# Two heads per group normalised on GpSimd in layer 1, two FFN clips moved ahead of a LayerNorm, and uneven last tiles

**Profile.** How to read it: one execution, slowest core, us unless ns; L and a number is a source line. 1 busy time by engine, 2 the same in 40 slices (tenths; PEclk the granted TensorE clock), 3 DMA queues, 4 the chain that set the end, 5 groups by cost and what they waited for, 6 DMA issues and landing times.

```text
span 379.4 us, 5155 instructions; the slowest of 8 cores (376.9 to 379.4 us)
## 1 busy us (share of the span) xinstructions
PE 367.3 (97%) x1861; PEld 302.6 (80%) x1861; DVE 298.3 (79%) x450; ACT 249.9 (66%) x425; POOL 67.8 (18%) x50
## 2 busy tenths in 40 slices
PE   7899999999999999999999999999988999999995
PEld 6687777887778787878787878988967997887774
DVE  1658647649877798989898989796799979889785
ACT  2626523254684889798898795962573888898941
POOL 1003114000301010101181435831711000000000
PEclk9899999999999999999999999999999999999999
DMA  7992723367951995989997667875910995956001
GB/s 176 282 340 80 250 82 105 111 229 182 308 172 18 335 292 175 279 221 315 268 318 190 228 159 244 218 202 171 287 40 0 232 294 182 220 184 212 0 1 50
DMA packets 23082, 72.57 MB, mean 191 GB/s; under 512 B 2640, under 2 KB 4000, under 8 KB 23056
## 3 DMA queue, kind: packets, MB, share of 16 engines
q1 hardware_dynamic: 23056, 72.24, 63.8%
HBM read 71.77 MB, written 0.46 MB: 190 GB/s over the span
## 4 chain that ended last, share of the span: by engine, by line
PE 76%; DVE 10%; ACT 8%; DMA 2%; issue 1%; POOL 1%; SPq 0%; DVEq 0%; ACTq 0%
PE bank L675 16%; PE bank L676 16%; PE bank L677 16%; PE bank L855 5%; PE bank L686 4%; PE bank L682 4%; PE bank L683 4%; PE bank L875 3%; PE bank L872 2%; DVE w_lo L1121 2%; PE bank L873 2%; ACT probs L1068 2%; DMA c_raw<-ctxT 2%; ACT probs L1072 2%; DVE wf_lo_values L1139 1%
## 5 line engine op out<-in xcount | busy, mean ns | idle before, releaser
L1121 DVE TENSOR_TENSOR w_lo<-w_raw,w_hi 128x1024 fp32r<-128x1024 f32 (+3 forms) x128 | 140.0, 1128 | 22.0 <-ACT w_hi L1018 17.6
L1018 ACT ACTIVATE w_hi<-w_raw 128x1024 fp32r<-128x1024 f32 (+3 forms) x127 | 121.3, 989 | 27.6 <-DMA w_raw<-wq 9.7
L675 PE MATMUL bank<-w_hi,xT 128*112 128x512 f32 (+1 forms) x148 | 55.7, 376 | 0.0
L677 PE MATMUL bank<-w_hi,xT 128*112 128x512 f32 (+1 forms) x148 | 55.6, 376 | 0.0
L676 PE MATMUL bank<-w_lo,xT 128*112 128x512 f32 (+1 forms) x144 | 54.0, 375 | 0.0
L675 PE MATMUL bank<-w_hi,cT 128*125 128x512 f32 (+1 forms) x120 | 47.4, 395 | 2.7 <-DVE w_lo L1121 2.7
L676 PE MATMUL bank<-w_lo,cT 128*125 128x512 f32 (+1 forms) x120 | 46.7, 389 | 0.0
L677 PE MATMUL bank<-w_hi,cT 128*125 128x512 f32 (+1 forms) x120 | 46.5, 388 | 0.0
L1068 ACT ACTIVATE probs<-bank,nmax 112x487 f32<-112x487 f32 x48 | 31.4, 667 | 5.3 <-DVE nmax L1272 5.0
L665 POOL TENSOR_SCALAR probs<-probs,rinv 112x487 f32<-112x487 f32 x12 | 8.3, 689 | 129.5 <-DVE rinv L1277 129.5
L677 PEld LDWEIGHTS bank<-w_hi,xT 128*112 128x112 f32 x148 | 25.8, 174 | 5.8
(11 more groups left out here) (173 smaller groups left out, 690.2 us busy)
## 6 DMA issues: line engine op xcount, KB each, us to landing
w_raw<-wo SPq DMA_DIRECT2D x44, 512.0 KB, 6.9
w_raw<-wq SPq DMA_DIRECT2D x32, 512.0 KB, 7.0
w_raw<-wq SPq DMA_DIRECT2D x16, 384.0 KB, 6.9
w_raw<-wv SPq DMA_DIRECT2D x8, 512.0 KB, 5.9
w_raw<-wf SPq DMA_DIRECT2D x8, 512.0 KB, 5.9
w_raw<-wk SPq DMA_DIRECT2D x7, 512.0 KB, 11.6
w_raw<-wv SPq DMA_DIRECT2D x8, 384.0 KB, 4.7
wf_raw_values<-wf SPq DMA_DIRECT2D x5, 512.0 KB, 6.4
```

The lines of the kernel that those rows point to most:

```text
L675: pe.matmul(out, stat[0], mov[0], start=start, stop=False)
L677: return pe.matmul(out, stat[1], mov[0], start=False, stop=stop)
L1018: act.activation(high_of(slab)[:, begun:], raw_of(slab)[:, begun:], ACT.Copy).then_inc(w_high, 1)
L1121: return dve.tensor_tensor(out, raw, f32(high), ALU.subtract)
```

**Starting point.**

| what | value |
|---|---|
| time, median of 3 | 380.4 us (379.9 to 380.65) |
| profiled execution: time, span of its slowest core | 381.31 us, 379.4 us |
| TensorE busy | 367.3 us, 97% |
| VectorE, ScalarE, GpSimd busy | 298.3, 249.9, 67.8 us |
| chain that ended last: PE, DVE, ACT | 76%, 10%, 8% |
| GpSimd normalisation of a head (L665) | 12 times, mean 689 ns |
| GpSimd clip of a slab (L641) | 7 times, 3.70 to 6.73 us |
| TensorE's transposes of the FFN's x (L735) | begin at 269.18 us |
| last add (L1318, 384, 384 and 256 columns) | begins at 375.25 us, 1.53 us in all |

**Task.**

```python
x = x + tanh(g_xattn[0]) * L0_xattn(layernorm(x), ctx)   # 32 heads of 128, 8 KV heads, q and k RMS-normed
x = x + tanh(g_ffn[0])   * L0_ffn(layernorm(x), weight)  # FP8-style scale and clip, 1024 x 1024
x = x + tanh(g_xattn[1]) * L1_xattn(layernorm(x), ctx)   # 16 heads of 96, 4 KV heads
x = x + tanh(g_ffn[1])   * L1_ffn(layernorm(x), ...)     # 8 routed low-rank experts, rank 16

# attention, per KV head: a group of 4 query heads
scores = einsum("bkgqd,bksd->bkgqs", q, k) * scale
attn   = softmax(scores)
out    = einsum("bkgqs,bksd->bkgqd", attn, v)

# L0_ffn
x_scale = 448 / max(max|x|, eps);  w_scale = 448 / max(max|w|, eps)
out = clip(x * x_scale, -448, 448) @ clip(w * w_scale, -448, 448) / (x_scale * w_scale)
```

**Change tried.** In layer 1 GpSimd normalises heads 0 and 2 of each group and ScalarE heads 1 and 3; layer 0 keeps head 0 on GpSimd. The sixth and seventh FFN clip stand ahead of the LayerNorm in the schedule, and GpSimd no longer waits for x before them. The last product, add and store go by tiles of 512, 384 and 128 columns. The places at which slabs are split are listed anew.

```diff
-UP_COLS = (slice(0, 384), slice(384, 768), slice(768, HID))
+UP_COLS = (slice(0, 512), slice(512, 896), slice(896, HID))
...
-NORMED_ON_ACT = (1, 2, 3)
+NORMED_ON_ACT = ((1, 2, 3), (1, 3))
...
-        for h in NORMED_ON_ACT:
+        for h in NORMED_ON_ACT[n]:
             put("NM", n, g, h)
...
     final_output(L0, range(2, G))
+    put("WP", 5)
+    put("WP", 6)
     put("LN", 1)
     put("XN", 1)
-    for k in range(5, KS - 1):
-        put("WP", k)
...
-HIGHS_AT = (3, 3, 5, 7, ...)
+HIGHS_AT = (3, 4, 5, 7, ...)
-LOWS_AT = (3, 3, 6, 7, ...)
+LOWS_AT = (3, 4, 6, 6, ...)
 CLIPS_AT = (
-    412,
+    403,
 )
...
-    pool_at = {e: i + 1 for i, e in enumerate(e for e in steps if e[0] == "SM" and e[3] not in NORMED_ON_ACT)}
+    pool_at = {e: i + 1 for i, e in enumerate(e for e in steps if e[0] == "SM" and e[3] not in NORMED_ON_ACT[e[1]])}
...
                     if at[e] == 1:
                         pool.wait_ge(most_chain, 6)
-                    if e[1] == 5:
-                        pool.wait_ge(x_spread, 2)
                     wait_loaded(pool, slab)
...
-                    if h not in NORMED_ON_ACT:
+                    if h not in NORMED_ON_ACT[n]:
                         pool.wait_ge(inverted, (at[e] + 1) // 2)
...
-                        if t == 0 and h in NORMED_ON_ACT:
+                        if t == 0 and h in NORMED_ON_ACT[n]:
                             pe.wait_ge(p_normed_act, at["NM", n, g, h])
```

**Predicted.** TensorE, busy for 97% of the span, was taken as the bound, so only stalls could be given back; FFN likeliest +0.4, layer 1 -1.2, last tiles about 0, together -0.8 us: 379.6 us, range 378.0 to 381.6.

**Outcome.** The kernel now needs 1.7% more time.

The changed kernel takes 386.48 us, the median of 6 runs (385.29 to 388.05), against 380.52 us of the kernel before, measured beside it: a ratio of 1.0167 (95% interval 1.0152 to 1.0182), about 6 us slower. The changed kernel's time is also outside the range that was given.

A forecast was written before the change was run, and what follows sets the result against it.

The forecast's parts named there:

- Layer 1: Layer 1's four attention groups: ScalarE normalises two heads instead of three, GpSimd the third; -0.7 to -2 us, likeliest -1.2.
- GpSimd's time for the third head: Layer 1's groups: GpSimd normalises the third head in 0.69 us, or about 1.2 where VectorE's splits slow it.
- The gain: Layer 1: each group saves at most 0.65 us of ScalarE's time; over four groups -0.7 to -2 us, likeliest -1.2.
- The clips ahead of the LayerNorm: FFN of layer 0: GpSimd clips the sixth and seventh slab before the rstd; -0.3 to +1.2 us, likeliest +0.4.
- the steps up to the stall: FFN of layer 0: clips end at 267.3 to 269, rstd starts 3.4 to 5 us later, TensorE stalls 1.6 to 3.1.
- the old wait of 1.28 us: FFN of layer 0: TensorE's 1.28 us wait for the low parts at 278.73 goes.
- the strongest way to the other side: FFN: clips slowed to 5 us each, late rstd costs TensorE 3 us, attention gives 1 back; ends at 382.2 us.
- The last tiles: End of the kernel: first product ends 0.17 us later, last add and store are shorter; about 0.

**Why the prediction was wrong.**

The forecast was 379.6 us, 0.8 us less than before. The change takes 6.0 us more (386.48 against 380.52 us), and the main cause is layer 1: with layer 1 alone changed the kernel takes 384.90 against 379.98 us (ratio 1.0132), with the rest alone changed 383.37 us (1.0084). Within layer 1 most of the loss is the new places of the splits, 383.40 us by themselves. The two parts don't add up to the whole, 4.9 and 3.4 us against 6.0, because the time is that of the slowest core, and in each execution the second loss is large on one to three cores only.

The traces show it by stages. Each stage runs from VectorE's variance of one LayerNorm to that of the next; the value is the median of the eight cores of the profiled execution, us, with the lowest and highest:

| stage | before | changed | layer 1 as before, the rest changed | only layer 1 changed | only the new places in layer 1 |
|---|---|---|---|---|---|
| layer 0's attention | 240.9 (239.8 to 241.9) | 242.2 (240.8 to 242.9) | 242.2 (241.5 to 243.7) | 240.5 (240.0 to 242.1) | 240.9 (240.1 to 241.7) |
| FFN | 25.0 on all | 23.7 (23.2 to 25.4) | 23.5 (23.2 to 27.0) | 25.0 on all | 25.0 on all |
| layer 1's attention | 81.6 (81.2 to 82.4) | 85.3 (84.5 to 86.2) | 81.3 (81.1 to 82.3) | 86.1 (84.6 to 86.2) | 84.7 (84.6 to 84.7) |
| from there to the end | 8.7 (8.6 to 8.7) | 9.0 (8.9 to 9.1) | 9.0 (8.9 to 9.1) | 8.7 (8.5 to 8.7) | 8.7 on all |

**Layer 1, forecast at -1.2 us, measured at +4.9 us.** Three steps failed.

- *GpSimd's time for the third head.* The forecast took 0.69 us, or about 1.2 where VectorE slows it. It took 4.72 and 2.72 us in the second and third group, and each time ended 0.56 us after the last of the four or two splits that VectorE ran meanwhile. Beside subtractions that VectorE began just before it, here by 0.18 us, GpSimd isn't slowed, it stands still. With VectorE made to wait until GpSimd had finished, the head took 0.69 us in both groups; with the head moved to GpSimd in the old kernel, where four splits of 4.08 us follow the second reciprocal, it took 4.45 us and the kernel 390.46 us. The row that told this was in the old trace: four splits in 4.08 us right behind that reciprocal.

```profile
325.03 0.17 DVE L1277 RECIPROCAL rinv<-rsum 112x2 f32<-112x2 f32 x1 [1.13 <-ACT probs L1068]
325.11 4.08 DVE L1121 TENSOR_TENSOR w_lo<-w_raw,w_hi 128x1024 fp32r<-128x1024 f32 x4
```

The lengthened clips were read as a factor on GpSimd's speed instead of as VectorE's time added to GpSimd's. The Trainium skill's page "SBUF — State Buffer", section "SBUF: two separate sides", says that VectorE with two SBUF inputs and GpSimd share a pair of ports under an exclusive lock, that whichever starts first has it for its whole instruction, and that the other fully blocks. The trace agrees for this head: VectorE starts first, and GpSimd takes 4.72 us beside four splits, 0.69 us beside none.

- *The gain.* The forecast took 0.7 to 2 us off TensorE's time for a shorter ScalarE queue. In layer 1 of the old kernel TensorE's matmuls waited 0.5 us in all for the heads that ScalarE normalises, so no more than about that was there to be had.
- *The new places of the splits.* The forecast gave the lists of places no price at all. In layer 1 alone they take the old kernel to 383.40 us, +3.4 us (1.0091): three splits stand ahead of a low part of the probabilities, and TensorE's waits from the third LayerNorm on rise from 2.6 to 5.7 us, 1.4 of them for that low part. With the third head put back on ScalarE in the changed kernel, layer 1's attention still takes 84.6 us or more on every core, as TensorE then waits for VectorE; the FFN of the slowest core took 26.7 us in the profiled execution against 25.0 before, and the kernel's time didn't fall (386.35 us). On top of the new places the head costs 1.5 us more (384.90 against 383.40 us), and a stretch at half the granted clock accounts for that: layer 1's attention takes 84.6 us on the two cores of that run whose clock stayed up, as with the new places alone, and 86.1 to 86.2 us on the six whose clock fell.

**The new places in layer 0, forecast at nothing.** Layer 0's attention takes 1.3 us longer in the changed kernel, and its median is 242.2 to 242.4 us in all four kernels with the new places there against 240.5 to 240.9 in all four with the old. No other edit acts in that stage, but the places were not tried there alone, and which wait it is stays open.

**The clips ahead of the LayerNorm, forecast at -0.3 to +1.2 us.** On the slowest core the steps up to the stall held nearly: the clips end at 268.2 (forecast 267.3 to 269), the rstd starts 4.2 us later (3.4 to 5), TensorE stalls for 1.33 us (1.6 to 3.1), and the old wait of 1.28 us goes. On five of the eight cores TensorE doesn't stall at all, and the FFN takes 1.3 to 1.9 us less than before: which is what the forecast's gains come to without the stall (1.28 us for the low part, and some 0.6 us for ScalarE that its sum holds without a row). This hides the loss in layer 0. The step that failed is from the sum on one core to the time of eight. With layer 1 as before, GpSimd's first clip starts at 258.1 us on one core and at 261.6 on another, because the slab lands when it lands; where it is late, TensorE waits 1.66 us and then runs at half clock for some 3 us, and the FFN takes 27.0 us instead of 25.0. That core sets the time: 382.3 us where seven others end by 378.6. So with layer 1 as before and the rest as changed the kernel is 3.4 us slower, layer 0's loss included. In the profiled execution of the whole change no clock fell there, and the FFN took at most 0.3 us more than before. The forecast named a late rstd as the strongest way to the other side, at 382.2 us and with attention giving 1 us back; the direction of that path was right, its gain from attention was not there.

**The last tiles, forecast at about 0.** From the last rstd to the end the cores take 8.4 to 8.5 us in the kernel before, with tiles of 384, 384 and 256 columns, and 8.7 to 8.9 us in the changed one, with 512, 384 and 128: about 0.3 us lost. The step that was off is that the later first product would be paid back by a shorter last add and store. On the slowest cores the first add starts 1.04 us after the first product instead of 0.87, later by the forecast 0.17, but the three adds take 1.53 us as before, and the stores begin 0.78 us after the first add instead of 0.64.

**What to carry to other kernels.**

Before work is given to an idle GpSimd, read what VectorE does in that very stretch: where VectorE has just begun a run of subtractions of two SBUF tiles, GpSimd's instruction ends only after the last of them, so its price is VectorE's run plus its own time, 4.7 us here for 0.7 us of work. A list of queue positions is a change like any other: price it by what now stands ahead of each operand that TensorE takes next. And where eight cores run the same program, ask of each new wait what it is on the core whose load lands last, since that core sets the time.

**What the runs showed of the hardware that was not expected.**

**Which of GpSimd and VectorE waits depends on a few tenths of a microsecond.** The traces of the kernel before hold both cases, in the same instruction on different cores (the first normalisation of layer 1). On core 4 VectorE's two splits begin 0.28 us into GpSimd's normalisation and take 2.08 us, on core 6 they begin 0.63 us into it and take 1.81; GpSimd takes 0.70 us both times:

```profile
306.62 0.70 POOL L665 TENSOR_SCALAR probs<-probs,rinv 112x487 f32<-112x487 f32 x1 [18.33 <-DVE rinv L1277]
306.90 2.08 DVE L1121 TENSOR_TENSOR w_lo<-w_raw,w_hi 128x768 fp32r<-128x768 f32 x2
...
306.53 0.70 POOL L665 TENSOR_SCALAR probs<-probs,rinv 112x487 f32<-112x487 f32 x1 [18.35 <-DVE rinv L1277]
307.16 1.81 DVE L1121 TENSOR_TENSOR w_lo<-w_raw,w_hi 128x768 fp32r<-128x768 f32 x2
```

On core 3 the splits begin 0.12 us ahead of GpSimd and on core 1 0.10 us behind it, and there GpSimd takes 2.16 and 2.39 us.

**A long GpSimd instruction can be held up by splits that begin after it.** In the trace of the kernel before, two splits begin 0.6 us into a clip, as the profile has its start, and still take 2.35 us, as without one; the clip takes 6.45 us instead of 3.70:

```profile
191.02 6.45 POOL L641 TENSOR_SCALAR wf_raw_keys<-wf_raw_keys,w_scl 128x1024 f32<-128x1024 f32 x1
191.63 2.35 DVE L1121 TENSOR_TENSOR w_lo<-w_raw,w_hi 128x1024 fp32r<-128x1024 f32 x2
```

The Trainium skill's page "SBUF — State Buffer", section "SBUF: two separate sides", has the pair held for the whole instruction by whichever engine starts first. In this row the two differ, and the measurement decides: by the recorded starts the clip was first and was the one that waited. A single split that begins 1.5 us into another clip of that trace takes its 1.22 us, and that clip its 3.71 us, so neither waits there:

```profile
209.53 3.71 POOL L641 TENSOR_SCALAR wf_raw_values<-wf_raw_values,w_scl 128x1024 f32<-128x1024 f32 x1
211.03 1.22 DVE L1121 TENSOR_TENSOR w_lo<-w_raw,w_hi 128x1024 fp32r<-128x1024 f32 x1
```

**TensorE's clock fell after short waits, on some cores only.** After the same wait of 1.78 us, for the head that GpSimd normalises, the granted clock went to 0.50 for some 3 us on four cores of the changed kernel and stayed at 1.00 on the other four, which cost the former about 1.6 us each (layer 1's attention took 86.1 to 86.2 us there, 84.5 to 84.6 on the others). A wait on eight cores is thus more than its length on the core that counts.

**Loads of the same slab land apart.** In one execution, with layer 1 as before and the rest changed, the first clip could begin at 258.1 us on one core and at 261.6 us on another, though the loads were issued only 1.35 us apart.
